# Output and down projections with the tokens on the partitions

## The chip, the cores and the metric

The kernel runs on one core of a Trainium2 chip. The metric is the time of one execution on the device in microseconds (us). A core has TensorE (matrix multiplies, PE in the profile, PEld for its weight loads), VectorE (DVE), ScalarE (ACT), GpSimd (POOL) and the DMA queues that SyncE (SP) feeds. The engines run side by side and are held together by semaphores that the program sets and waits for.

## The reference

The input `x` is 16 batches of 512 tokens with 128 features. After a layer norm, two branches read the same normalised tokens, and their results are added to `x`:

```
xn = layernorm(x)
x + attention(xn) + ffn(xn)
attention: q, k, v projections with rotary positions, 16 heads of 8, 4 kv heads,
           softmax over 512 keys, context @ Wo.T + bo
ffn:       gate = lin(xn, w_gate); y = lin(xn, w_up); lin(silu(gate) * y, w_down)
           (352 hidden features)
lin(a, w): both operands rounded in blocks of 16 to FP4 values with a scale per block, then a @ w.T
```

All of it is float32. The sum at the end is what the change is about: `context @ Wo.T`, the three chunks of the down projection (128, 128 and 96 hidden features) and the bias are all added up in one PSUM bank.

## The kernel before

One program, written out by hand for every engine, with a loop over i = -2 to 16 that each engine unrolls. In pass i the stages of several batches run beside each other: A (projections) for batch i+2, B (scores for the row maxima) for batch i+1, C (transposed scores, exponentials, context) and F (gate, up, rounding of the hidden values) for batch i, and O (down and output projections and the store) for batch i-1. So stage O runs in passes 1 to 16, in pass 16 alone.

A pass has 32 slots. TensorE goes through them in pairs, n and n+1 for even n, in the fixed order `ORDER` (line 78): `T` are transposed scores (`scoresT`, L549, two in each slot), `s` scores (`scores`, L536), `c` a context group (L561, eight narrow matmuls that run four abreast in the array), `u` the small units of `UNITS` (line 71). A unit of an even slot stands ahead of the context group, one of an odd slot behind it. The lines here are those of the listing at the end of this section.

All small units share one PSUM bank, `misc`. A unit writes it, ScalarE or VectorE takes it out (the functions called `take`), and the next unit waits for that on the semaphore `taken[...]`. `before(i)` says which unit stood last in the pass before.

The output of batch i-1 uses the slots so:

- 20, 22, 24: `hT`, four transposes each (L509) of a chunk of the hidden values, `hh`; ScalarE copies each to `hT` (L657), with the hidden feature on the partitions and 512 tokens in a row.
- 25, 26, 27 (`DOWN`): `down` (L526). Weights `wdT` are the stationary operand, 512 tokens of `hT` the moving one, so that the sum has output features on the partitions. The third chunk has one row more for the bias. Chunk 0 starts the accumulation in `misc`.
- 28: `outT` (L515), which adds `wo` times the context `ctxn` of GpSimd (L1003). It waits for `s_ctxn`. ScalarE copies the sum to `oT` (L653).
- 29: `out`, four transposes of `oT` (L518) back to tokens on the partitions. VectorE adds `x` and writes `ob` (L799), and SyncE stores it (L432).

With both operands f32, one `nc.tensor.matmul` shows in the profile as two weight loads and two matmuls; a transpose shows as one of each.

In slot 28 VectorE has the second half of `hidden_magic` (L721 and L725, 704 elements) ahead of the add to `ob`. Its main work is `maximum` (L764), one reduction over two banks of scores a slot; the scores use a ring of four banks. ScalarE's main work is the exponentials (L669), two a slot.

Of the kernel before, what the change touches and what calls it, by code (L numbers as in the profile page):

```python
# [36 lines left out]
P = 128  # L37
# [37 lines left out]
         28: ("outT", -1, 0), 29: ("out", -1, 0), 31: ("mT", 1, 1)}  # L75
# [6 lines left out]
         "gate": "F", "up": "F", "hT": "O", "outT": "O", "out": "O"}  # L82
PER = {"mT": KV, "xnT": 1, "q": 1, "qrot": 1, "k": 1, "v": 1, "xqT": 1, "gate": TT, "up": TT,
       "hT": 3, "outT": 1, "out": 1}
# [22 lines left out]
def before(i):  # L107

    if isinstance(i, int) and i < 1:
        return ("mT", 0, 1) if i == 0 else ("v", 0, 0) if i == -1 else None  # L110
    return ("mT", i, 1) if not isinstance(i, int) or i < NB else ("out", i - 2, 0)


def block_kernel(nc, x, wqT, wqrT, wkkT, wvT, woT, bq2, bk2, bv_rows, bo_row, ctx_rows, w_ffn,
                 rope_q, rope_k, eye, q_scr, k_scr, d_scr, out):
    ctx = ExitStack()
    with ctx:
# [75 lines left out]
        oT = sb("oT", [P, S])  # L193
# [74 lines left out]
        s_held_sp = sem("waits_of_sync")  # L268
        s_held_pool = sem("waits_of_gpsimd")
# [13 lines left out]
        def bank(kind, b):  # L283

            if isinstance(b, int) and b == 0 and kind in ("qrot", "k", "v"):
                return {"qrot": cps, "k": scT[:, 0, :], "v": scT[:, 1, :]}[kind]
            return misc

        def last_batch(b):
            return isinstance(b, int) and b == NB - 1  # L290
# [5 lines left out]
        counted = {}  # L296

        def held(eng, s, v):


            eng.wait_ge(s, v)
            if not isinstance(v, int) and eng in counted:
                eng.sem_inc(counted[eng], 1)

        def gate(eng, s, v):

            if not (isinstance(v, int) and v <= 0):
                held(eng, s, v)

        def past(b):  # L310

            return not isinstance(b, int) or b >= 2
# [24 lines left out]
        def gather_sums(sp, b, gp):  # L337

            held(sp, s_ctx, 2 * b + gp + 1)
# [8 lines left out]
        def _(sp):  # L348
            counted[sp] = s_held_sp
# [10 lines left out]
            held(sp, s_ones, 7)  # L360

            def load_max(b, par, g):

                held(sp, taken["mT"], b * KV + g + 1)
                sp.dma_start(Q[KC:KM, par, GH * g:GH * g + GH, :], mrow[:, :]).then_inc(s_m[g], 16)
# [8 lines left out]
            def store_q(b, j):  # L374
                held(sp, s_qp, 3 * b + j + 1)
                sp.dma_start(q_scr[:, j, :, :], qp[:, j, :]).then_inc(s_qw, 16)

            def store_k(b, j):
                held(sp, s_kp, 3 * b + j + 1)
                sp.dma_start(bass.AP(tensor=k_scr.tensor, offset=j * 32 * S,  # L380
                                     ap=[[P, TT], [S, 32], [1, P]]),
                             kp[:, j, :]).then_inc(s_kw, 16)

            def load_q(b, par, g):
                if g == 0:
                    held(sp, s_qw, 3 * 16 * (b + 1))
                gate(sp, s_scT, TILES * (b - 2) + 16 * (g + 1) if past(b) else 0)

                sp.dma_start(Q[0:KC, par, GH * g:GH * g + GH, :],
                             repeated(q_scr, g * 3 * 32 * S, 24, GH * S, GH * S)).then_inc(s_q[g], 16)  # L390

            def body(i, par, st):
                if "O" in st:
                    gather_sums(sp, i - 1, 1)
                if "C" in st:
                    load_max(i, par, 2)
                if "O" in st:
                    held(sp, s_drec, i)
# [3 lines left out]
                    held(sp, s_dw, 2 * 16 * i)  # L402
                    gate(sp, s_ctxn, i - 1)
                    sp.dma_start(rep[:, :], repeated(d_scr, 0, 16, S, S, inner=HD)).then_inc(s_rep, 16)
                if "A" in st:
                    for half in range(2):
                        gate(sp, s_k[half], 3 * 16 * (i + 2))
                    for j in range(3):
                        store_k(i + 2, j)
                    for g in range(KV):  # L410
                        gate(sp, s_q[g], 16 * (i + 2))
                    for j in range(3):
                        store_q(i + 2, j)
                if "C" in st:
                    load_max(i, par, 3)
                if "A" in st:
                    load_q(i + 2, par, 0)
                    if "S" not in st:
                        load_q(i + 2, par, 1)
                    held(sp, s_kw, 3 * 16 * (i + 3))  # L420
                    load_k(i + 2, par, 0)
                    if "S" in st:
                        load_q(i + 2, par, 1)
                if "C" in st:
                    gather_sums(sp, i, 0)
                if "B" in st:
                    load_max(i + 1, 1 - par, 0)
                if "A" in st:
                    load_q(i + 2, par, 2)
                if "O" in st:  # L430
                    held(sp, taken["out"], i)
# [8 lines left out]
            held(sp, s_out, 16 * NB)  # L440
# [3 lines left out]
        def _(pe):  # L444
# [15 lines left out]
            def unit(u, par):  # L460
# [15 lines left out]
                if kind == "k":  # L476
                    pe.wait_ge(taken["xnT"], b + 1)
                    if isinstance(b, int) and b == 0:
                        pe.wait_ge(s_w, 16 * 9)
# [87 lines left out]
            def body(i, par, st):  # L567
# [34 lines left out]
        def _(act):  # L602
# [26 lines left out]
            def take(u):  # L629
# [42 lines left out]
            def body(i, par, st):  # L672
                us = units(i, st)
                for n in range(SLOTS):
# [5 lines left out]
                    if n in us and us[n][0] in ("mT", "xnT", "xqT", "gate", "up", "hT", "outT"):  # L680
# [215 lines left out]
        def _(pool):  # L896
            counted[pool] = s_held_pool

# [5 lines left out]
            held(pool, s_ones, 3)  # L904
# [8 lines left out]
            def split(src, res, parts, s_step, n, s_part):  # L913


                for j in range(3):
# [3 lines left out]
                    if j < 2:  # L920
                        held(pool, s_part, 3 * n + j + 1)
                        nc.gpsimd.tensor_tensor(res, src if j == 0 else res, parts(j),  # L922
                                                ALU.subtract).then_inc(s_step, 1)
                        held(pool, s_step, 2 * n + j + 1)

            def split_max(b, g):
                n = KV * b + g
                held(pool, s_max, 32 * b + 8 * g + 8)
# [3 lines left out]
            def split_q(b):  # L932
                held(pool, taken["qrot"], b + 1)
                nc.gpsimd.tensor_tensor(qs[:, :], qc[:, :], qs[:, :], ALU.add).then_inc(s_qadd0, 1)
                held(pool, s_qadd0, b + 1)
# [3 lines left out]
            def split_k(b):  # L939
                held(pool, taken["k"], b + 1)  # L940
                nc.gpsimd.tensor_tensor(kres[:, :], kk[:, 0, :], kk[:, 1, :], ALU.add).then_inc(s_kadd, 1)
                held(pool, s_kadd, b + 1)
# [6 lines left out]
            def rounding(v, mag, st, s_t, k, s_q):  # L949

                nc.gpsimd.tensor_tensor(v, v, mag, ALU.add).then_inc(s_t, 1)  # L951
                held(pool, s_t, 2 * k + 1)
                nc.gpsimd.tensor_tensor(v, v, mag, ALU.subtract).then_inc(s_t, 1)  # L953
                held(pool, s_t, 2 * k + 2)
                nc.gpsimd.tensor_tensor(blocks(v), blocks(v), each(st[:, 1, :]), ALU.mult).then_inc(s_q, 1)  # L955

            def hidden(b, k, par):
                held(pool, s_u, TT * b + k + 1)
                held(pool, taken["up"], TT * b + k + 1)
# [11 lines left out]
            def quotient_h(b, j, par):  # L971
                v, _, st4, k = half(b, j, par)
                held(pool, s_hr, k + 1)
                quotient(v, st4, s_hv)

            def rounding_h(b, j, par):
                v, mag, st4, k = half(b, j, par)
                held(pool, s_hm, k + 1)
                rounding(v, mag, st4, s_ht, k, s_hq)

            def place_v(b, par):

                held(pool, taken["v"], b + 1)
# [7 lines left out]
            def mask_context(b, gp):  # L991

                held(pool, s_ctx, 2 * b + gp + 1)
# [3 lines left out]
            def divide_context(b):  # L997
                held(pool, s_cm, 2 * b + 2)
                gate(pool, ready["outT"], b)
                nc.gpsimd.tensor_tensor(ctxn[:, :], cm[:, 0, :], cm[:, 1, :], ALU.add).then_inc(s_cmerge, 1)  # L1000
                held(pool, s_cmerge, b + 1)
                held(pool, s_rep, 16 * (b + 1))
                nc.gpsimd.tensor_tensor(ctxn[:, :], ctxn[:, :], rep[:, :], ALU.mult).then_inc(s_ctxn, 1)  # L1003

            def body(i, par, st):
# [14 lines left out]
                if "B" in st:  # L1020
                    held(pool, s_xr, i + 2)
                    held(pool, ready["xnT"], i + 2)
# [7 lines left out]
                if "B" in st:  # L1030
                    split_max(i + 1, 0)
                    held(pool, s_xm, i + 2)
# [15 lines left out]
            def prepare():  # L1048

                held(pool, s_wlate, 16 * 3)  # L1050
                held(pool, s_wq, 3)
                nc.gpsimd.tensor_tensor(blocks(wf), blocks(wf), each(wst[:, 3, :]),
                                        ALU.mult).then_inc(s_wq, 1)
                held(pool, s_wq, 6)
                nc.gpsimd.tensor_tensor(wf, wf, wmag, ALU.add).then_inc(s_wq, 1)
                held(pool, s_wq, 7)
                nc.gpsimd.tensor_tensor(wf, wf, wmag, ALU.subtract).then_inc(s_wq, 1)
                held(pool, s_wq, 8)
# [67 lines left out]
```

## Time and profile before

| | us |
|---|---|
| median of 3 runs (1076.69 to 1078.6) | 1077.65 |
| the profiled execution | 1079.08 |
| its span, first to last instruction | 1077.3 |
| TensorE busy | 1011.0 (94%) |
| VectorE busy | 870.2 (81%) |
| ScalarE busy | 707.8 (66%) |
| GpSimd busy | 614.6 (57%) |
| mean granted TensorE clock | 0.960 |

The busy time of TensorE counts matmuls whose modelled ends overlap, so a busy engine is not one at its peak. The time between two starts is the better measure of what a group of matmuls takes. The chain of waits is the work that ended last, followed back from the last instruction. The clock is a share of full speed (2.4 GHz): 1.00, or 0.50 (1.2 GHz).

### The profile page before, as it was taken

The page shows a single profiled execution, that of the slowest core. Times are in us where ns is not written, and L with a number is a line of the kernel's source. Part 1 is how long each engine was busy: PE and PEld are TensorE (multiplying, and loading weights), DVE is VectorE, ACT ScalarE, POOL GpSimd, SP SyncE. Part 2 cuts the span into 40 slices and gives each one's busy share as a digit, 9 for nine tenths or more (in the row PEclk, how much of TensorE's full clock was granted, in tenths as well). Part 3 has the DMA queues.
Part 4 walks back from the last instruction along what each step waited for, and adds up shares of the span by engine and source line. Part 5 has one row for each costly group of instructions (what it writes and reads, how often), then busy time and mean ns, then how long its engine had stood idle before and what let it go on. Part 6 is the DMA issues. An engine that isn't in the chain of part 4 may idle for free.

```text
span 1077.3 us, 16198 instructions
## 1 busy us (share of the span) xinstructions
PE 1011.0 (94%) x5385; PEld 353.8 (33%) x5385; DVE 870.2 (81%) x1209; ACT 707.8 (66%) x1385; POOL 614.6 (57%) x913
## 2 busy tenths in 40 slices
PE   2389999999999999999999999999999999999995
PEld 1123333333333333333333333333333333333232
DVE  5997989887888889798887989888888978888430
ACT  0006786776767776676777677676777767677692
POOL 5351847557483846647484755748385574746361
PEclk9557999999999999999999999999999999999898
DMA  6110111111111111101111111111111110110000
GB/s 228 61 43 34 43 42 39 53 29 52 33 56 39 42 46 31 54 29 54 43 48 37 39 55 29 56 33 55 40 38 49 31 50 33 55 40 3 11 14 31
DMA packets 36805, 48.53 MB, mean 45 GB/s; under 512 B 16497, under 2 KB 23410, under 8 KB 36722
## 3 DMA queue, kind: packets, MB, share of 16 engines
q1 hardware_dynamic: 34562, 43.56, 12.1%
q10 hardware_dynamic: 2160, 3.93, 1.0%
q8 instruction: 43, 0.70, 0.3%
q14 instruction: 40, 0.33, 0.1%
HBM read 33.59 MB, written 12.58 MB: 43 GB/s over the span
## 4 chain that ended last, share of the span: by engine, by line
PE 80%; DVE 12%; issue 2%; DMA 2%; ACT 2%; SPq 1%; POOL 1%; POOLq 0%; DVEq 0%
PE cps L561 21%; PE scT L549 18%; PE sc L536 18%; DVE negm L764 8%; PE misc L501 6%; PE misc L526 4%; PE misc L509 2%; PE misc L473 2%; DVE gt L794 1%; PE misc L515 1%; PE misc L475 1%; PE sc L549 1%; ACT probs L669 1%; PE misc L488 1%; PE misc L518 1%
## 5 line engine op out<-in xcount | busy, mean ns | idle before, releaser
L764 DVE TENSOR_REDUCE negm<-sc 128x2 f32<-128x1024 f32 x512 | 605.6, 1212 | 128.1 <-PE sc L536 125.8
L669 ACT ACTIVATE probs<-scT 128x512 f32<-128x512 f32 x960 | 521.5, 595 | 221.0 <-PE scT L549 216.3
L536 PE MATMUL sc<-K,Q 72*128 72x512 bf16 x1024 | 359.3, 394 | 36.3 <-DMA K<-k_scr 17.9
L549 PE MATMUL scT<-Q,K 75*128 75x512 bf16 x960 | 366.6, 384 | 2.5 <-ACT probs L669 2.5
L561 PE MATMUL cps<-probs,V 128*32 128x512 f32 x2048 | 274.5, 608 | 0.5 <-ACT probs L669 0.5
L549 PEld LDWEIGHTS scT<-Q,K 75*128 75x128 bf16 x960 | 94.4, 98 | 249.8 <-ACT probs L669 176.3
L962 POOL TENSOR_TENSOR hh<-gt,up 128x352 f32<-128x352 f32 x64 | 59.5, 930 | 168.9 <-ACT up L650 106.6
L536 PEld LDWEIGHTS sc<-K,Q 72*128 72x128 bf16 x1024 | 99.6, 99 | 152.6 <-DVE negm L764 55.5
L951 POOL TENSOR_TENSOR hh<-hh,hmag 128x704 f32<-128x704 f32 x32 | 53.7, 1678 | 83.5 <-DVE hmag L725 83.5
L947 POOL TENSOR_TENSOR hh<-hh,hst 128x704 f32<-128x704 f32 x32 | 44.3, 1385 | 59.4 <-DVE hst L821 59.4
L561 PEld LDWEIGHTS cps<-probs,V 128*32 128x32 f32 x2048 | 40.4, 108 | 107.8 <-ACT probs L669 81.0
L953 POOL TENSOR_TENSOR hh<-hh,hmag 128x704 f32<-128x704 f32 x32 | 53.6, 1675 | 2.5
L526 PE MATMUL misc<-hT,wdT 128*128 128x512 f32 (+1 forms) x96 | 52.0, 626 | 0.7 <-ACT hT L657 0.7
L794 DVE SCALAR_TENSOR_TENSOR gt<-th,gs 128x352 f32<-128x352 f32 x64 | 42.2, 659 | 9.6 <-ACT th L662 9.6
L501 PE MATMUL misc<-wgT,xqT 128*128 128x352 f32 x128 | 49.0, 464 | 0.0
L501 PE MATMUL misc<-wuT,xqT 128*128 128x352 f32 x128 | 48.4, 459 | 0.0
L638 ACT COPY mrow<-misc 48x128 bf16<-48x128 bf16 x64 | 16.5, 258 | 45.3 <-PE misc L464 33.2
L955 POOL TENSOR_TENSOR hh<-hh,hst 128x704 f32<-128x704 f32 x32 | 44.5, 1391 | 2.5
L922 POOL TENSOR_TENSOR qs<-qs,qp 128x512 f32<-128x512 f32 x32 | 37.6, 1176 | 2.7
L669 ACT ACTIVATE probs<-sc 128x512 f32<-128x512 f32 x64 | 33.4, 602 | 6.2 <-PE sc L549 6.2
L917 POOL TENSOR_SCALAR qp<-qs 128x512 bf16<-128x512 f32 x48 | 32.6, 679 | 4.2
L994 POOL TENSOR_SCALAR cm<-craw,rows 128x512 f32<-128x512 f32 x32 | 22.1, 691 | 22.2 <-DVE craw L808 22.2
(114 smaller groups left out, 1036.0 us busy)
## 6 DMA issues: line engine op xcount, KB each, us to landing
Q<-q_scr SPq DMA_DIRECT2D x64, 288.0 KB
q_scr<-qp SPq DMA_DIRECT2D x48, 128.0 KB
K<-k_scr SPq DMA_DIRECT2D x96, 48.0 KB
rep<-d_scr SPq DMA_DIRECT2D x16, 256.0 KB, 3.4
out<-ob SPq DMA_DIRECT2D x16, 256.0 KB, 2.0
x_all<-x ACTq DMA_DIRECT2D x15, 256.0 KB, 7.1
k_scr<-kp SPq DMA_DIRECT2D x48, 32.0 KB
Q<-mrow SPq DMA_DIRECT2D x64, 12.0 KB
```

The source lines that it names most:

```text
L501: return nc.tensor.matmul(misc[:, 0:FF], xqT[:, k * P:k * P + P], (wgT if kind == "gate" else wuT)[:, :], start=True, stop=True)
L526: nc.tensor.matmul(misc[:, :], wdT[0:n, c, :], hT[0:n, c, :], start=c == 0, stop=False)
L536: nc.tensor.matmul(sc[:, q % NS, :], Q[0:KC, par, h, t * P:t * P + P], K[0:KC, par, h // GH, :], start=True, stop=True).then_inc(s_sc, 1)
L549: nc.tensor.matmul(transposed(b, e), K[0:KM, par, g, c * P:c * P + P], Q[0:KM, par, GH * g + j, :], start=True, stop=True).then_inc(s_scT, 1)
L561: last = nc.tensor.matmul(cps[32 * j:32 * j + 32, :], V[:, par, c, g, :], probs[:, (4 * m + j) % NP, :], start=m % 8 == 0, stop=m % 8 == 7 ...
L669: nc.scalar.activation(probs[:, e % NP, :], transposed(b, e), ACT.Exp, scale=SCALE).then_inc(s_exp, 1)
L764: nc.vector.tensor_reduce(negm[:, g, col:col + 2], sc[:, q % NS:q % NS + 2, :], AX.X, ALU.max, negate=True).then_inc(s_max, 1)
L794: nc.vector.scalar_tensor_tensor(gt[:, k % 2, :], th[:, k % 2, :], 1.0, gs[:, k % 2, :], ALU.add, ALU.mult).then_inc(s_u, 1)
L951: nc.gpsimd.tensor_tensor(v, v, mag, ALU.add).then_inc(s_t, 1)
L953: nc.gpsimd.tensor_tensor(v, v, mag, ALU.subtract).then_inc(s_t, 1)
L955: nc.gpsimd.tensor_tensor(blocks(v), blocks(v), each(st[:, 1, :]), ALU.mult).then_inc(s_q, 1)
L962: nc.gpsimd.tensor_tensor(hh[:, par, k, :], gt[:, k % 2, :], up[:, k % 2, :], ALU.mult).then_inc(s_h, 1)
```

## The change

The down chunks and the output projection swap their operands. Stationary is now a tile of 128 tokens (of `hT` or `ctxn`), moving are the 128 columns of `wdT` or `wo`, so each needs four matmuls, one for each quarter of `misc`, and the sum has the tokens on the partitions as `ob` does. The unit `outT`, the copy to `oT` and the four transposes are gone; `out` in slot 29 is now the output projection. Waits that named `outT` name `out`. Helper code that only counted waits is cleared away (`held` becomes `wait_ge`), with nothing issued differently.

```diff
-         28: ("outT", -1, 0), 29: ("out", -1, 0), 31: ("mT", 1, 1)}
+         29: ("out", -1, 0), 31: ("mT", 1, 1)}
...
-        oT = sb("oT", [P, S])
...
-                if kind == "outT":
-
-                    pe.wait_ge(s_ctxn, b + 1)
-                    return nc.tensor.matmul(misc[:, :], wo[:, :], ctxn[:, :], start=False, stop=True)
-
+                pe.wait_ge(s_ctxn, b + 1)
                 for t in range(TT):
-                    last = nc.tensor.transpose(misc[:, t * P:t * P + P], oT[:, t * P:t * P + P],
-                                               ident[:, :])
+                    last = nc.tensor.matmul(misc[:, t * P:t * P + P], ctxn[:, t * P:t * P + P], wo[:, :],
+                                            start=False, stop=t == TT - 1)
                 return last
 
             def down(b, c):
 
                 n = BROW + 1 if c == 2 else FCH[c][1]
                 pe.wait_ge(taken["hT"], 3 * b + c + 1)
-                nc.tensor.matmul(misc[:, :], wdT[0:n, c, :], hT[0:n, c, :], start=c == 0, stop=False)
+                for t in range(TT):
+                    nc.tensor.matmul(misc[:, t * P:t * P + P], hT[0:n, c, t * P:t * P + P],
+                                     wdT[0:n, c, :], start=c == 0 and t == 0, stop=False)
...
-                            if prev and u[0] != "outT" and bank(u[0], u[1]) is misc:
+                            if prev and u[0] != "out" and bank(u[0], u[1]) is misc:
                                 pe.wait_ge(taken[prev[0]], nth(prev))
...
-                elif kind == "outT":
+                elif kind == "hT":
                     gate(act, ready["out"], b)
-                    nc.scalar.copy(oT[:, :], misc[:, :]).then_inc(taken[kind], 1)
-                elif kind == "hT":
-                    gate(act, ready["outT"], b)
                     n = FCH[k][1]
                     nc.scalar.copy(hT[0:n, k, :], misc[0:n, :]).then_inc(taken[kind], 1)
...
             def divide_context(b):
-                held(pool, s_cm, 2 * b + 2)
-                gate(pool, ready["outT"], b)
+                pool.wait_ge(s_cm, 2 * b + 2)
+                gate(pool, ready["out"], b)
```

## Rows read from the trace of the kernel before

**Rows 1.** The page, part 1: busy us (share of the span) xinstructions.
```profile
PE 1011.0 (94%) x5385; PEld 353.8 (33%) x5385; DVE 870.2 (81%) x1209; ACT 707.8 (66%) x1385; POOL 614.6 (57%) x913
```
**Rows 2.** Stretches: length, busy (xcount) of PE, PEld, DVE, ACT, POOL, then PEclk.
```profile
502.00:563.00 61.00, 60.31 (x336) 21.37 (x334) 52.02 (x67) 43.84 (x86) 36.77 (x56) 1.00 0.13 43
```
**Rows 3.** Chain of waits: its shares (page), and where TensorE leads again in a pass.
```profile
PE 80%; DVE 12%; issue 2%; DMA 2%; ACT 2%; SPq 1%; POOL 1%; POOLq 0%; DVEq 0%
...
554.28 0.39 PE sc L536
```
**Rows 4.** Timeline of TensorE, down chunks (start us, us, instruction, xcount), and L526's durations.
```profile
504.41 1.02 PE L526 MATMUL misc<-hT,wdT 128*128 128x512 f32 x2
505.36 1.06 PE L561 MATMUL cps<-probs,V 128*32 128x512 f32 x8
...
L526 PE MATMUL misc<-hT,wdT x96: 591/593/697, 192.9 to 1064.8; 128*128 128x512 f32 x64, 97*128 97x512 f32 x32
...
568.11 1.12 PE L526 MATMUL misc<-hT,wdT 97*128 97x512 f32 x2
569.08 0.38 PE L549 MATMUL scT<-Q,K 75*128 75x512 bf16 x1
```
**Rows 5.** The v unit behind a context group: its loads, and the matmul after it.
```profile
483.92 0.38 PE L549 MATMUL scT<-Q,K 75*128 75x512 bf16 x1
...
483.01 0.97 PEld L488 LDWEIGHTS misc<-wv,xnT 128*128 128x128 f32 x8 [0.84 <-ACT up L650]
...
L488 PEld LDWEIGHTS misc<-wv,xnT x8: 186/192/192, 483.0 to 483.8; 128*128 128x128 f32 x8
```
**Rows 6.** A gate unit ahead of a context group.
```profile
519.60 0.76 PE L501 MATMUL misc<-wgT,xqT 128*128 128x352 f32 x2
520.29 1.07 PE L561 MATMUL cps<-probs,V 128*32 128x512 f32 x8
```
**Rows 7.** Timeline of TensorE, slots 28 and 29, then slot 30.
```profile
570.63 0.39 PE L549 MATMUL scT<-Q,K 75*128 75x512 bf16 x1
...
571.81 1.06 PE L561 MATMUL cps<-probs,V 128*32 128x512 f32 x8
572.81 0.66 PE L518 MATMUL misc<-ident,oT 128*128 128x128 f32 x4
573.30 0.38 PE L549 MATMUL scT<-Q,K 75*128 75x512 bf16 x1
...
574.86 0.39 PE L549 MATMUL scT<-Q,K 75*128 75x512 bf16 x1
575.18 1.07 PE L561 MATMUL cps<-probs,V 128*32 128x512 f32 x8
```
**Rows 8.** Waits: us in total, times, longest.
```profile
PE misc L518 <- ACT oT L653: 0.7, 1, 0.7
```
**Rows 9.** Timeline of VectorE, slots 28 to 31 (idle before and its releaser in brackets).
```profile
573.50 0.69 DVE L799 TENSOR_TENSOR ob<-misc,x_all 128x512 f32<-128x512 f32 x1
...
574.38 2.35 DVE L764 TENSOR_REDUCE negm<-sc 128x2 f32<-128x1024 f32 x2 [0.18 <-PE sc L536]
...
577.32 2.35 DVE L764 TENSOR_REDUCE negm<-sc 128x2 f32<-128x1024 f32 x2 [0.59 <-PE sc L536]
```
**Rows 10.** Chain of waits in the last two passes (start us, us, what).
```profile
1012.61 1.87 PE cps L561 x8
...
1069.07 2.09 PE misc L515 x2
...
1071.18 0.59 ACT oT L653
...
1071.82 1.13 PE misc L518 x4
```
**Rows 11.** Table of stretches near the end.
```profile
1010.00:1015.00 5.00, 5.00 (x18) 1.66 (x18) 0.45 (x1) 2.66 (x5) 0.00 (x0) 0.50 0.00 0
1070.00:1075.00 5.00, 2.26 (x6) 0.72 (x4) 0.69 (x1) 0.58 (x1) 0.00 (x0) 0.50 0.10 36
```

More of the change, by code:

```diff
@@ L81 @@
 STAGE = {"mT": "B", "xnT": "A", "q": "A", "qrot": "A", "k": "A", "v": "A", "xqT": "F",
-         "gate": "F", "up": "F", "hT": "O", "outT": "O", "out": "O"}
+         "gate": "F", "up": "F", "hT": "O", "out": "O"}
 PER = {"mT": KV, "xnT": 1, "q": 1, "qrot": 1, "k": 1, "v": 1, "xqT": 1, "gate": TT, "up": TT,
-       "hT": 3, "outT": 1, "out": 1}
+       "hT": 3, "out": 1}
 def stages(i):
@@ L107, in before @@
 def before(i):
-    if isinstance(i, int) and i < 1:
-        return ("mT", 0, 1) if i == 0 else ("v", 0, 0) if i == -1 else None
-    return ("mT", i, 1) if not isinstance(i, int) or i < NB else ("out", i - 2, 0)
+    if i < 0:
+        return ("v", 0, 0) if i == -1 else None
+    return ("mT", i, 1) if i < NB else ("out", i - 2, 0)
 def block_kernel(nc, x, wqT, wqrT, wkkT, wvT, woT, bq2, bk2, bv_rows, bo_row, ctx_rows, w_ffn,
@@ L283, in bank @@
         def bank(kind, b):
-            if isinstance(b, int) and b == 0 and kind in ("qrot", "k", "v"):
+            if b == 0 and kind in ("qrot", "k", "v"):
                 return {"qrot": cps, "k": scT[:, 0, :], "v": scT[:, 1, :]}[kind]
@@ L289, in last_batch @@
         def last_batch(b):
-            return isinstance(b, int) and b == NB - 1
+            return b == NB - 1
         def transposed(b, e):
             return sc[:, e % NS, :] if last_batch(b) else scT[:, e % 2, :]
[L296 to L303, printed above, removed]
         def gate(eng, s, v):
[L307 to L312, printed above, removed]
+            if v > 0:
+                eng.wait_ge(s, v)
         def nth(unit):
@@ L337, in gather_sums @@
         def gather_sums(sp, b, gp):
-            held(sp, s_ctx, 2 * b + gp + 1)
+            sp.wait_ge(s_ctx, 2 * b + gp + 1)
             gate(sp, s_drec, b)
@@ L348, in _ @@
         def _(sp):
-            counted[sp] = s_held_sp
             load_x(sp, 0)
@@ L385, in load_q @@
                 if g == 0:
-                    held(sp, s_qw, 3 * 16 * (b + 1))
-                gate(sp, s_scT, TILES * (b - 2) + 16 * (g + 1) if past(b) else 0)
+                    sp.wait_ge(s_qw, 3 * 16 * (b + 1))
+                gate(sp, s_scT, TILES * (b - 2) + 16 * (g + 1))
                 sp.dma_start(Q[0:KC, par, GH * g:GH * g + GH, :],
@@ L397, in body @@
                 if "O" in st:
-                    held(sp, s_drec, i)
+                    sp.wait_ge(s_drec, i)
                     gate(sp, s_rep, 16 * (i - 1))
@@ L401, in body @@
                         sp.dma_start(d_scr[:, gp, :], drec[64 * gp:64 * gp + 64, :]).then_inc(s_dw, 16)
-                    held(sp, s_dw, 2 * 16 * i)
+                    sp.wait_ge(s_dw, 2 * 16 * i)
                     gate(sp, s_ctxn, i - 1)
@@ L419, in body @@
                         load_q(i + 2, par, 1)
-                    held(sp, s_kw, 3 * 16 * (i + 3))
+                    sp.wait_ge(s_kw, 3 * 16 * (i + 3))
                     load_k(i + 2, par, 0)
@@ L430, in body @@
                 if "O" in st:
-                    held(sp, taken["out"], i)
+                    sp.wait_ge(taken["out"], i)
                     sp.dma_start(out[i - 1], ob[:, :]).then_inc(s_out, 16)
@@ L439, in _ @@
             iterate(sp, body)
-            held(sp, s_out, 16 * NB)
+            sp.wait_ge(s_out, 16 * NB)
         @block.tensor
@@ L477, in unit @@
                     pe.wait_ge(taken["xnT"], b + 1)
-                    if isinstance(b, int) and b == 0:
+                    if b == 0:
                         pe.wait_ge(s_w, 16 * 9)
@@ L679, in body @@
                         exponential(i, 2 * n + 1)
-                    if n in us and us[n][0] in ("mT", "xnT", "xqT", "gate", "up", "hT", "outT"):
+                    if n in us and us[n][0] in ("mT", "xnT", "xqT", "gate", "up", "hT"):
                         take(us[n])
@@ L903, in _ @@
             nc.gpsimd.memset(V[:], 0.0).then_inc(s_ones, 1)
-            held(pool, s_ones, 3)
+            pool.wait_ge(s_ones, 3)
             for g in range(KV):
@@ L939, in split_k @@
             def split_k(b):
-                held(pool, taken["k"], b + 1)
+                pool.wait_ge(taken["k"], b + 1)
                 nc.gpsimd.tensor_tensor(kres[:, :], kk[:, 0, :], kk[:, 1, :], ALU.add).then_inc(s_kadd, 1)
-                held(pool, s_kadd, b + 1)
+                pool.wait_ge(s_kadd, b + 1)
                 gate(pool, s_kw, 3 * 16 * b)
@@ L972, in quotient_h @@
                 v, _, st4, k = half(b, j, par)
-                held(pool, s_hr, k + 1)
+                pool.wait_ge(s_hr, k + 1)
                 quotient(v, st4, s_hv)
@@ L991, in mask_context @@
             def mask_context(b, gp):
-                held(pool, s_ctx, 2 * b + gp + 1)
+                pool.wait_ge(s_ctx, 2 * b + gp + 1)
                 nc.gpsimd.tensor_scalar(cm[:, gp, :], craw[:, gp, :], rows[:, gp:gp + 1], 0.0,
@@ L1020, in body @@
                 if "B" in st:
-                    held(pool, s_xr, i + 2)
-                    held(pool, ready["xnT"], i + 2)
+                    pool.wait_ge(s_xr, i + 2)
+                    pool.wait_ge(ready["xnT"], i + 2)
                     quotient(flat(1 - par), xst, s_xv)
@@ L1031, in body @@
                     split_max(i + 1, 0)
-                    held(pool, s_xm, i + 2)
+                    pool.wait_ge(s_xm, i + 2)
                     rounding(flat(1 - par), xmag[:, :], xst, s_xt, i + 1, s_xq)
```

47 lines of the change are left out of this document (22 added, 25 removed).

## The prediction

> **What bounds the kernel now.** The views were read in this order: the page's busy shares, the chain of waits, a table of stretches, the engine timelines of two slots, the waits, and the tail. TensorE is busy for 94% of the span, VectorE 81%, ScalarE 66%, GpSimd 57% [rows 1]. Busy shares alone decide nothing, so the second look is at the chain: 80% of it is TensorE. A stretch of 61 us in the steady state, nearly one pass of the loop, has 60.3 us of TensorE, 52 of VectorE, 43.8 of ScalarE and 36.8 of GpSimd, at clock 1.00 [rows 2]. Inside such a pass the chain runs over VectorE for some 16 us, until 554.28, and over TensorE for nearly all the rest [rows 3]; the slots of the change, 24 to 29, come at 563 to 574, in the TensorE part. What TensorE saves or spends there therefore moves the end, as long as no other engine takes over.
>
> **The columns are conserved, the instructions are not.** An f32 matmul is issued as two weight-load and matmul pairs: one line of 512 columns shows x2, the two matmuls 0.43 us apart (1.02 in all less 0.59 for one) [rows 4]. So 128 columns stream in 0.43/4 = 0.107 us. A chunk of the down projection goes from 2 pairs (one stationary weight tile, 512 moving columns) to 8 pairs (four stationary token tiles, 128 moving columns each): 8 x 0.107 is the same 0.86 us of streaming, but 8 weight loads instead of 2, each hidden only behind 0.107 us.
>
> The nearest row is the v unit: 8 pairs, f32 128x128 stationary, 32 moving columns. Its loads take 0.97 us in all; less 0.19 for the last one, 7 intervals of 0.111 us [rows 5]. The load is what sets that rhythm, because 32 columns stream in 0.027 us. With 128 columns, if load k+1 runs beside matmul k, each interval is the larger of 0.111 and 0.107, so 0.111 us. That they do run side by side is what other rows show: the two 352-column matmuls of a gate unit start at 519.60, the next group at 520.29, which is 0.69 us for 2 x 0.107 x 352/128 = 0.59 us of streaming and the same 0.1 us ahead of a context group as elsewhere, with no room for the second load [rows 6].
>
> What speaks against it is a rule of the Trainium skill, TensorE: Matmul & The Clock Gate, Part 3, "What overlaps and what doesn't": a weight load overlaps with running matmuls only where their row groups differ. Here every load and matmul uses all rows, so by that rule nothing would be hidden. Rows 6 contradict it for 352 columns; no row shows a full f32 load beside 128 f32 columns. The result that it would give is the first rival.
>
> **Down projection: +0.09 us a pass.** Places behind a context group (slots 25 and 27) show their first load in the open. Old: 568.11 to the next matmul at 569.08, 0.97 us (0.96 to 0.97 in both). New: the v unit takes 0.91 (483.01 to 483.92) [rows 5] and its last matmul is 0.107 - 0.027 = 0.08 longer: 0.99. That is +0.03 each. The place ahead of a context group (slot 26): old 504.41 to 505.36, 0.95 us, of which 0.86 streams and 0.09 is the gap ahead of the context group [rows 4]; new 7 x 0.111 + 0.107 + 0.09 = 0.98, +0.03. Three chunks: +0.09.
>
> **Output projection: -0.36 us a pass.** Slot 28 loses its matmul: from the scoresT before it to the context group it is 1.18 us with it (570.63 to 571.81) and 0.32 us without, as slot 30 shows (574.86 to 575.18): -0.86 [rows 7]. Slot 29, behind the context group, loses four transposes (572.81 to 573.30, 0.49) and gains an 8-pair group of 0.99: +0.50. Sum -0.36. Together -0.27 us a pass.
>
> **What lies beside.** The copy to `oT` (0.59 us of ScalarE in the tail [rows 10], x16) goes. TensorE's transposes waited for it only once in 16 passes, 0.7 us, in the tail [rows 8]; the context group between them hid it elsewhere. I count nothing for it in the loop. The wait on `s_ctxn` moves from slot 28 to slot 29: in the loop nothing held TensorE at the old place (its matmul starts 0.23 us after the scoresT ahead of it, 571.81 less 0.95 against 570.63 [rows 7], a plain step), so it won't at a later one. Behind it in TensorE's queue stand scoresT 58 and the scores after. No DMA is moved; the store of `ob` still follows the same add.
>
> VectorE needs a look, since slot 28 shrinks by 0.36 us. It does the two steps of `hmag`, the add to `ob` from 573.50 to 574.19, and then waits 0.18 us for the scores [rows 9]. The transposes ended at 572.81 + 0.66 = 573.47 [rows 7]. With the new group the sum is ready near 573.1 and the add still starts at 573.50, behind `hmag`. So VectorE now starts the next reduction at 574.19 and not near 574.0 when the scores come. Those two reductions end near 576.55, and the scores that need their banks come near 576.9; the next idle time, 0.59 us at 577.32, shrinks to about 0.4. The lag dies out, and the 0.27 us pass through.
>
> In the 16 us where VectorE leads, its queue is full from work that TensorE released earlier; it moves with TensorE. The pass has output work in i = 1 to 15, so the loop gives 15 x 0.27 = 4.0 us.
>
> **The tail, -1.7 us.** The last batch has its output chain in the open: outT 2.09, copy 0.59, transposes 1.13, with the gaps 3.88 us from 1069.07 to 1071.82 + 1.13 = 1072.95 [rows 10], at half clock (0.50 over 1070 to 1075) [rows 11]. The new group streams the same columns as the old matmul, 2.09 us, plus 8 x 0.004 x 2 us for loads a little longer than their matmuls: 2.15. That saves 1.7 us. The last batch's down matmuls start by 1064.8 [rows 4], over 4 us before the output matmul at 1069.07, which waits for the inverses to come by DMA: they count nothing.
>
> **Sum.** 4.0 + 1.7 = 5.7 us. The profiled execution took 1079.08 us (span 1077.3), so 1073.4; it is 1.4 us above the median 1077.65, so the forecast is 1077.65 - 5.7 = 1071.9 us, -0.5%.
>
> **Bounds of the unknown.** The price of a pair is the one unknown. From below: a group costs what the v unit does, its last matmul hidden: 0.91 behind a context group, 0.90 ahead of one. Down -0.17, output 0.91 - 0.49 - 0.86 = -0.44, -0.6 a pass, -9 in the loop, -1.8 in the tail: 1077.65 - 10.8 = 1066.9. From above: nothing is hidden, 0.107 + 0.107 = 0.214 a pair. I take 0.111, since the v row is a load of exactly this form and rows 6 show the overlap.
>
> **Rivals.**
> 1. *Loads don't hide behind 128 columns* (slower; slots 25 to 29 of each pass). A group is 8 x 0.214 = 1.71 us: three down chunks +2.24, output 1.71 - 0.49 - 0.86 = +0.36, +2.6 a pass, +39 over 15; the tail -0.3 (16 half-clock streams of 0.213 and 0.2 = 3.6 against 3.88). 1116 us. It decides from a pair of 0.120 us on: 32 pairs x 0.009 eat the 0.27. For it: no row with 128 f32 columns. Against: rows 6. 8%.
> 2. *A dearer handover*: both streams are nearly equal, and each may wait for the other a little. At 0.125 us a pair it is 32 x 0.014 = +0.45, +0.18 a pass, +2.7 in all, less 1.6 in the tail: 1078.7. 8%.
> 3. *VectorE or the exponentials become the bound*: the loop's gain is given back as their idle time; the tail stays: 1075.9. For: VectorE's slack in slot 29 falls from 0.18 to nothing. Against: 0.59 us idle right after [rows 9]. 8%.
> 4. *The clock changes beside*: the granted clock is 0.50 over 1010 to 1015, after VectorE's last reductions held TensorE [rows 11]. The chain there pays 1.87 us for a context group [rows 10] that takes 1.00 at full clock [rows 7], so 5 us at half clock lose 2.5, with their edges about 3. If the dip doesn't come back when everything runs 4 us earlier, 1069; another dip would cost as much, 1075. 12% and 4%.
> 5. *The change does nothing in the loop but reorder*, as if the transposes and copy had been free, and the down chunks are dearer by the 0.09: about 1077.3. Against: rows 7 price them on the chain. 2%.
>
> **How the numbers follow.** Forecast 58%, rivals as above. What can be told from no change is 0.2%, 2.2 us. Faster by more than that (under 1075.5): the forecast, rival 4's both signs, 0.74, and a hundredth for values of rival 2 near 0.115: 0.75. Within: rivals 3, 5 and most of 2: 0.15. Slower: rival 1 and the rest of 2: 0.10. The range 1066.8 to 1077.0 holds the forecast, rivals 3 and 4 and the bound from below; out are rivals 1, 2 and 5. The forecast's own range is 1070 to 1074.
>
> **What would show it.** The down lines with x8 pairs a chunk, from first start to next group 0.99 behind and 0.98 ahead of a context group; weight loads 0.111 apart; the out line 0.99, no `oT`; slot 28 from scoresT to context 0.32; VectorE's idle time in slot 30 about 0.4; the tail from `ctxn` to `ob` 2.15. Wrong if the pairs lie over 0.120 us apart, or if the chain in slots 28 to 31 turns to VectorE.

## The result and the profile after

The changed kernel takes 1072.59 us (median of 11 runs, 1070.67 to 1076.49), the kernel before, run beside it, 1079.02 us (11 runs, 1076.69 to 1081.19). The ratio is 0.9947 with a 95% interval of 0.9933 to 0.996: 5.7 us less, between 4.3 and 7.2 (the two medians themselves lie 6.4 apart). The forecast was 5.7 us less and 1071.9 us. A second set of 12 runs gave 0.9952 (0.9932 to 0.9973), so 5.2 us less.

The page of the changed kernel first, its parts 1 and 4. They answer to [rows 1] and [rows 3].

```profile
span 1069.8 us, 16807 instructions
PE 1003.3 (94%) x5705; PEld 385.6 (36%) x5705; DVE 867.7 (81%) x1209; ACT 698.3 (65%) x1369; POOL 614.8 (57%) x913
...
PE 79%; DVE 12%; issue 2%; DMA 2%; ACT 2%; SPq 1%; POOL 1%; POOLq 0%; DVEq 0%
```

TensorE has 320 pairs of weight load and matmul more (16 batches times 20: three chunks of +6, output +2), ScalarE 16 copies less (x1385 to x1369). No other engine has taken TensorE's place in the chain. Shares of busy time show nothing of the gain: 94% before and after.

The places that changed are seen in TensorE's timeline (start us, us, instruction, xcount), slots 24 to 31 of one steady pass. It answers to [rows 4] and [rows 7].

```profile
560.81 1.16 PE L506 MATMUL misc<-wdT,hT 128*128 128x128 f32 x8
561.80 0.38 PE L530 MATMUL scT<-Q,K 75*128 75x512 bf16 x1
...
563.59 1.06 PE L506 MATMUL misc<-wdT,hT 128*128 128x128 f32 x8
564.58 1.07 PE L542 MATMUL cps<-probs,V 128*32 128x512 f32 x8
...
568.12 0.39 PE L530 MATMUL scT<-Q,K 75*128 75x512 bf16 x1
568.45 1.06 PE L542 MATMUL cps<-probs,V 128*32 128x512 f32 x8
569.44 1.16 PE L497 MATMUL misc<-wo,ctxn 128*128 128x128 f32 x8
570.43 0.38 PE L530 MATMUL scT<-Q,K 75*128 75x512 bf16 x1
```

Start to next start is what counts. Behind a context group a down chunk takes 561.80 - 560.81 = 0.99 us (0.97 before), ahead of one 564.58 - 563.59 = 0.99 (0.95 before); the forecast said 0.99 and 0.98. Slot 28 is empty, 568.12 to 568.45 = 0.33 us from the transposed scores to the context group (1.18 before, 0.32 forecast). The output group takes 0.99 us.

The weight loads of the first of these groups, two rows that show the rhythm (first load 560.81, the other seven from 560.92, the last 0.19 long):

```profile
560.81 0.97 PEld L506 LDWEIGHTS misc<-wdT,hT 128*128 128x128 f32 x8 [0.84 <-ACT hT L635]
...
560.92 0.86 PEld L506 LDWEIGHTS misc<-wdT,hT 128*128 128x128 f32 x7
```

(0.97 - 0.19)/7 = 0.111 us a pair, exactly that of the v unit in [rows 5], though a matmul now streams four times as many columns. The Trainium skill, TensorE: Matmul & The Clock Gate, section "LDWEIGHTS (loading the stationary operand)", gives a load its columns over 1.2 in ns, which makes an estimate of 107 ns for 128 columns. The first load, in the open from 560.81 to 560.92, took 0.11 us, and the interval is 0.111, so both agree with it within 0.004 us.

VectorE in the same slots, which answers to [rows 9]:

```profile
570.47 0.53 DVE L703 TENSOR_SCALAR hmag<-hmag 128x704 f32<-128x704 f32 x1
570.91 0.68 DVE L777 TENSOR_TENSOR ob<-misc,x_all 128x512 f32<-128x512 f32 x1
571.51 2.36 DVE L742 TENSOR_REDUCE negm<-sc 128x2 f32<-128x1024 f32 x2
574.46 2.36 DVE L742 TENSOR_REDUCE negm<-sc 128x2 f32<-128x1024 f32 x2 [0.59 <-PE sc L517]
```

The 0.18 us of idle time after the add is gone, but the 0.59 us of slot 30 are all still there, where 0.4 was expected.

### The profile page after: what moved, and what is told of

It is laid out like the page before. It is cut to its first block, busy times and chain, and to the rows that moved or that the text cites. A ratio compares the mean times of both kernels' runs of the same rounds, so it can differ in the third digit from the quotient of the medians.

```text
span 1069.8 us, 16807 instructions
## 1 busy us (share of the span) xinstructions
PE 1003.3 (94%) x5705; PEld 385.6 (36%) x5705; DVE 867.7 (81%) x1209; ACT 698.3 (65%) x1369; POOL 614.8 (57%) x913
## 4 chain that ended last, share of the span: by engine, by line
PE 79%; DVE 12%; issue 2%; DMA 2%; ACT 2%; SPq 1%; POOL 1%; POOLq 0%; DVEq 0%
PE cps L542 21%; PE scT L530 18%; PE sc L517 18%; DVE negm L742 8%; PE misc L484 6%; PE misc L506 4%; PE misc L492 2%; PE misc L456 2%; PE misc L497 2%; DVE gt L772 1%; PE sc L530 1%; ACT probs L647 1%; PE misc L458 1%; PE misc L471 1%; PE misc L447 1%
## 5 line engine op out<-in xcount | busy, mean ns | idle before, releaser
L506 PEld LDWEIGHTS misc<-wdT,hT 128*128 128x128 f32 (+1 forms) x384 | 47.7, 192 | 26.6 <-ACT hT L635 13.5
L506 PE MATMUL misc<-wdT,hT 128*128 128x128 f32 (+1 forms) x384 | 53.5, 283 | 0.7 <-ACT hT L635 0.7
```

Of the source, the lines that this page charges most:

```text
L506: nc.tensor.matmul(misc[:, t * P:t * P + P], hT[0:n, c, t * P:t * P + P], wdT[0:n, c, :], start=c == 0 and t == 0, stop=False)
```

## Where the 7.5 us between the two traces are

The two profiled executions differ by 1077.3 - 1069.8 = 7.5 us, more than the 5.7 of the ratio. To see which part is the change's, take the start of the first transposed scores of each pass from TensorE's timeline, worked out for both:

| stretch | before | after | difference |
|---|---|---|---|
| start to pass i = 1 | 145.26 | 144.23 | -1.0 |
| passes 1 to 13, each | 61.75 to 61.76 | 61.49 to 61.50 | -0.26 each, -3.4 |
| pass 14 | 61.82 | 63.18 | +1.4 |
| pass 15 to the tail's output group | 59.17 | 57.47 | -1.7 |
| that group to the add | 3.90 | 1.19 | -2.7 |

The steady passes are alike to 0.01 us, so -0.26 a pass is sharp. By slot pairs (time between the first transposed scores of one pair and the next, median of 12 passes) it is +0.032 in 24, +0.065 in 26, -0.358 in 28 and within 0.003 in the thirteen others.

Pass 15 has the -0.26 of the change, too, so the loop gives 15 x 0.26 = 3.9 us. In the tail 1.8 us are the change's, as shown below. Most of the rest is the clock: 1.6 us the wrong way in pass 14; 1.3 us in pass 15, where 6.8 us at half clock had become 3.4 us; 0.9 us in the tail. The 1.0 us at the start stays without a cause: over all the traces here the first steady pass begins between 144.1 and 146.9 us, whichever form the output has.

Pass 14 first. The table of stretches (length, busy of PE, PEld, DVE, ACT, POOL, then PEclk), first before and then after. Each has the 5 us ahead of the same context group, which starts at 967.4 in the one and at 963.0 in the other, and what follows:

```profile
962.40:967.40 5.00, 3.75 (x23) 1.02 (x25) 4.93 (x9) 2.72 (x6) 1.98 (x2) 1.00 0.17 54
967.40:972.40 5.00, 5.00 (x30) 1.51 (x30) 4.07 (x8) 3.96 (x9) 0.09 (x1) 1.00 0.02 3
```

```profile
958.00:963.00 5.00, 3.75 (x23) 1.02 (x25) 4.93 (x9) 2.72 (x6) 1.98 (x2) 1.00 0.15 52
963.00:966.40 3.40, 3.40 (x12) 0.71 (x13) 1.15 (x2) 1.39 (x4) 0.00 (x0) 0.50 0.00 0
```

In this pass no projections are left, and VectorE holds TensorE for longer than elsewhere. In both, TensorE was busy for 3.75 of the 5 us, with the same 23 instructions, and every other engine did the same to 0.01 us. Before, it kept 1.00, so 2.4 GHz. After, the granted clock went to half, 1.2 GHz, for the next 3.4 us, and the context group there took 1.86 us instead of 1.00. Its chain, from the wait ahead of it:

```profile
957.38 1.00 issue
...
963.00 1.86 PE cps L542 x8
```

The same idle time thus had no price in one execution and 1.6 us in another (63.18 against 61.5 or 61.6; where no dip comes, pass 14 is 0.04 to 0.07 us longer than a steady pass). In a second trace of the changed kernel the dip lasted 6.8 us and the pass 64.15 us, so it cost 2.6. At the end it went the other way: in the tail the changed kernel's first trace has the output group at full clock. The chains of the tail (start us, us, what), which answer to [rows 10], of the first trace of the changed kernel, and of a second one from another execution:

```profile
1064.30 1.17 PE misc L497 x8
1065.47 0.02 issue
1065.49 0.69 DVE ob L777
```

```profile
1066.96 2.09 PE misc L497 x8
1069.05 0.02 issue
1069.07 0.69 DVE ob L777
```

At half clock the group takes 2.09 us, where the forecast said 2.15, and the tail is 3.90 - 2.11 = 1.8 us shorter, like with like; in the first trace 2.7, of which 0.9 is the clock. With the loop's 3.9 the change is worth 5.7 us at equal clocks. Of the 7.5 us between the two traces that leaves 1.8 us of clock, start and one transfer (the reload of the inverses in the tail, 0.2 us shorter).

## Experiments

All pass lengths here are worked out in the way just described.

| kernel | pass us | slots 24 | 26 | 28 | 30 | ratio to before |
|---|---|---|---|---|---|---|
| before | 61.75 | 4.23 | 4.70 | 4.23 | 3.16 | |
| changed | 61.49 | +0.03 | +0.065 | -0.36 | 0 | 0.9947 (0.9933 to 0.996) |
| down chunks alone | 61.87 | +0.03 | +0.06 | 0 | 0 | 0.9993 (0.9978 to 1.0008) |
| output alone | 61.40 | 0 | 0 | -0.36 | 0 | 0.9919 (0.9904 to 0.9934) |
| cut to 256 columns | 61.78 | +0.005 | +0.01 | +0.005 | 0 | one run |
| cut to 128 | 61.90 | +0.03 | +0.065 | +0.03 | 0 | 0.9998 (0.9985 to 1.0011) |
| cut to 64 | 65.25 | +0.87 | +1.745 | +0.87 | 0 | one run |
| copy twice | 62.00 | 0 | 0 | +0.24 | 0 | 1.0055 (1.0033 to 1.0076) |

A slot pair where VectorE leads (18) differs by up to 0.03 us between executions (0.018 between two of the same kernel); it makes a part of the pass lengths.

### The two halves of the change, each by itself

The down chunks alone, on the kernel before:

```diff
-                nc.tensor.matmul(misc[:, :], wdT[0:n, c, :], hT[0:n, c, :], start=c == 0, stop=False)
+                for t in range(TT):
+                    nc.tensor.matmul(misc[:, t * P:t * P + P], hT[0:n, c, t * P:t * P + P],
+                                     wdT[0:n, c, :], start=c == 0 and t == 0, stop=False)
```

> The kernel before with only the down chunks in the new form; the output projection, the copy and the transposes are the old ones, so the sum it stores is not the reference's. Theory (a pair of weight load and matmul costs the larger of a load, 0.111 us, and the stream, and the first load is in the open behind a context group): slot pair 24 +0.03 us, slot pair 26 +0.065, all others 0; a pass 61.85 instead of 61.75; 15 passes +1.4 us, tail 0; ratio 1.001. Rival 1 (the loads don't hide): +0.75 a chunk, +2.2 a pass, +34 us. Rival 2 (what the changed kernel lost in the slots 24 to 27 belongs to the missing outT, not to the chunks): 0.

A pass of 61.87 us, +0.032 and +0.064 in the two slot pairs, nothing in 28; 1078.29 us, ratio 0.9993. The price lies where the theory put it, rival 1 is off by a factor of twenty, and rival 2 had nothing there. The total doesn't show this price: its interval, -2.4 to +0.9 us, even leaves out the +1.4 us that the slot pairs give. The trace shows where such a sum can go: its loop is longer, but near the end it has 3.4 us at half clock where the kernel before had 6.8, and its tail lasts 3.30 us instead of 3.90, since the clock fell only in the middle of `outT`. Whether that holds for the other executions isn't shown.

The output alone, on the changed kernel:

```diff
-                for t in range(TT):
-                    nc.tensor.matmul(misc[:, t * P:t * P + P], hT[0:n, c, t * P:t * P + P],
-                                     wdT[0:n, c, :], start=c == 0 and t == 0, stop=False)
+                nc.tensor.matmul(misc[:, :], wdT[0:n, c, :], hT[0:n, c, :], start=c == 0, stop=False)
```

> The changed kernel with the old down chunks (weights stationary, 512 moving columns), so the sum it stores is not the reference's. Theory: slot pair 28 shortens by 0.36 us (-0.86 for the matmul, +0.50 for eight pairs in place of four transposes), slots 24 to 27 as before; a pass 61.39; 15 passes -5.4 us, the tail -1.7 at half clock or -2.7 at full clock; together -7.1 to -8.1, ratio 0.993. Rival (VectorE takes the place in slot 28 when more is saved): less than 0.30 us a pass, and idle time of VectorE in slot 30 under 0.5 instead of 0.59.

-0.358 us in slot pair 28, nothing elsewhere in the pass, 61.40 us; 1070.84 us, ratio 0.9919. The halves add: +0.10 and -0.36 make the -0.26 of the change. (Apart from each other both halves give a wrong sum, since the two must leave it in the same orientation.)

### What a pair costs

Does the price hang on the swap of operands or on the cutting? The kernel before with its old orientation, cut:

```diff
-                nc.tensor.matmul(misc[:, :], wdT[0:n, c, :], hT[0:n, c, :], start=c == 0, stop=False)
+                for t in range(S // 128):
+                    nc.tensor.matmul(misc[:, t * 128:t * 128 + 128], wdT[0:n, c, :],
+                                     hT[0:n, c, t * 128:t * 128 + 128], start=c == 0 and t == 0, stop=False)
```

and `outT` in the same way; 256 and 64 in place of 128 in the two others.

> The kernel before with its old orientation (weights stationary, tokens moving) and each down chunk and outT cut into four matmuls of 128 columns; copy and transposes stay. Theory (number of pairs and columns alone set the price): +0.03 in slot pair 24, +0.065 in 26, +0.03 in 28; +0.125 a pass, 15 passes +1.9 us, ratio 1.002. Rival (the price is that of token tiles as the stationary operand, which differ from pair to pair, while here the same weights are loaded again): 0 to +0.02 a pass, weight loads closer than 0.111 us.

+0.033, +0.065 and +0.031: the same as with swapped operands. (Here, too, the interval of the total, -1.6 to +1.2 us, leaves out the +1.9 us of the slot pairs.) Loading the same weights again is no cheaper than loading new tiles.

> As the kernel cut to 128 columns, with eight matmuls of 64 columns each: 16 pairs for each down chunk and outT, streams of 0.053 us. Theory (interval is the larger of load and stream): loads stay 0.111 apart, a group takes 0.109 + 15 x 0.112 + 0.053 = 1.84 us behind a context group instead of 0.96, and 1.82 ahead of one instead of 0.95: 4 x 0.87 = +3.5 a pass, +52 us, about 1131. Rival a (load and stream lie one behind the other in part, and 128 columns only happened to be even): 0.111 + 0.053 = 0.164 a pair, +6.7 a pass, +100 us. Rival b (a load gets shorter where the stream is short, since they contend): under 0.10 a pair, under +2.7 a pass.

1134.79 us, a pass of 65.25, +3.5. Weight loads and the group ahead of a context group:

```profile
584.29 1.86 PEld L531 LDWEIGHTS misc<-hT,wdT 128*128 128x128 f32 x16 [0.84 <-ACT hT L663]
...
587.91 1.90 PE L531 MATMUL misc<-hT,wdT 128*128 128x64 f32 x16
589.74 1.06 PE L567 MATMUL cps<-probs,V 128*32 128x512 f32 x8
```

(1.86 - 0.19)/15 = 0.111 us again, and 589.74 - 587.91 = 1.83 for the group, as the larger of load and stream has it (1.82). A sum of both, 0.164 a pair, would be 2.7.

> The kernel before in its old orientation with each down chunk and outT cut into two matmuls of 256 columns: 4 pairs, streams of 0.213 us, twice a load. Theory (larger of load and stream): only the small step between two matmuls is added, under 0.01 us a group, a pass 61.75 to 61.80. Rival (each further pair costs a fixed time whatever its columns, as 0.03/6 = 0.005 us in the cut to 128): two more pairs, +0.01 a group, +0.04 a pass.

61.78 us, +0.005 a group; 1078.66 us. That is two more pairs at 0.0025 us each, half of what the rival said (0.02 instead of 0.04 us a pass) and under the 0.01 of the theory. So the whole series fits one rule: at 512 and 256 columns the loads are hidden, at 128 the load is just the longer one (0.111 against 0.107), at 64 it is twice as long as the stream and sets everything. What the 0.0025 us are made of isn't shown.

### The copy and VectorE's slack

```diff
+                    nc.scalar.copy(spare[:, :], misc[:, :])
                     nc.scalar.copy(oT[:, :], misc[:, :]).then_inc(taken[kind], 1)
```

> The kernel before with one more ScalarE copy of the sum (0.585 us) ahead of the copy to oT, into a spare tile. Theory (in the loop the copy lies under the context group, which takes 0.99 us; ScalarE's queue has room): the copy then ends 0.6 us later, near the end of the context group, so 0 to 0.3 us a pass in slot pair 28, and 0.6 us in the tail; under 5 us in all. If the copy were on the path in the loop (rival: the removed copy brought part of the gain), +0.59 a pass, +9.4 us.

+0.24 us in slot pair 28; 1083.36 us, ratio 1.0055. First the copy and the transposes' loads in the kernel before, then both copies, the loads and the transposes here:

```profile
571.92 0.58 ACT L653 COPY oT<-misc 128x512 f32<-128x512 f32 x1 [0.25 <-PE misc L515]
572.81 0.42 PEld L518 LDWEIGHTS misc<-ident,oT 128*128 128x128 f32 x4 [0.84 <-ACT oT L653]
```

```profile
510.22 0.59 ACT L654 COPY spare<-misc 128x512 f32<-128x512 f32 x1 [0.25 <-PE misc L516]
510.70 0.59 ACT L655 COPY oT<-misc 128x512 f32<-128x512 f32 x1
511.34 0.42 PEld L519 LDWEIGHTS misc<-ident,oT 128*128 128x128 f32 x4 [1.07 <-ACT oT L655]
511.35 0.66 PE L519 MATMUL misc<-ident,oT 128*128 128x128 f32 x4 [0.17 <-ACT oT L655]
```

TensorE's row has a wait of 0.17 us that the single copy never caused in the loop. (The load's row names the copy both times; with the single copy that was no wait, since the copy had ended 0.30 us before.) The second copy starts 0.48 us behind the first, not 0.59, since the two overlap. With the single copy the loads start at 572.81 and the copy ends at 571.92 + 0.58, 0.30 us earlier by the unrounded times; here the distance is 0.05 us (511.34 against 510.70 + 0.59): 0.25 us of the 0.48 lay in the cover that the context group gives, 0.24 show. So the first copy had 0.25 us to spare, and taking it away brought nothing in the loop. The rise of the median, 5.3 us, is more than 15 x 0.24 + 0.5 = 4.1; this trace, too, has 3.4 us at half clock in pass 14 (63.65 us instead of 61.99).

The same for VectorE, on the changed kernel:

```diff
+                    nc.vector.tensor_tensor(spare[:, :], misc[:, :],
+                                            x_all[:, bass.ds(TT * b, TT), :].rearrange("p t c -> p (t c)"),
+                                            ALU.add)
                     nc.vector.tensor_tensor(ob[:, :], misc[:, :],
```

> The changed kernel with VectorE's add of the sum and x done twice in slot 29, the first time into a spare tile (+0.60 us of VectorE a pass). Theory (VectorE has slack here: it was idle 0.59 us in slot 30 and the scores have a ring of four banks): the idle time of slot 30 falls from 0.59 to near 0 and a pass costs 0 to 0.1 us more, under 1.5 us in all, besides 0.6 in the tail. Rival (VectorE bounds this place already, so each of its 0.60 us shows): +9 us.

This one I missed: a pass takes 61.72 us, +0.26 in slot pair 30 and -0.045 in 0, so +0.22 where 0 to 0.1 was expected (1076.07 us, ratio to the kernel before 0.997, 0.9952 to 0.9988). VectorE and TensorE from the add on:

```profile
573.27 0.68 DVE L781 TENSOR_TENSOR ob<-misc,x_all 128x512 f32<-128x512 f32 x1
...
573.87 4.70 DVE L743 TENSOR_REDUCE negm<-sc 128x2 f32<-128x1024 f32 x4
...
576.27 0.11 PEld L518 LDWEIGHTS sc<-K,Q 72*128 72x128 bf16 x2 [0.59 <-DVE negm L743]
```

Four reductions in a row, no idle time left, and the scores wait for the second one. Of 0.60 us, 0.38 were slack. The 0.59 us of idle time is not the slack: the reductions of slot 30 wait for scores, but those scores in turn wait for a bank that an earlier reduction frees, and that limit comes first (the 0.59 us <-DVE in the last row). The rival would have had +0.60.

### Two versions that follow from it

If only the first load behind a context group is exposed, units should stand ahead of it. First the output projection in the empty slot 28:

```diff
-         29: ("out", -1, 0), 31: ("mT", 1, 1)}
+         28: ("out", -1, 0), 31: ("mT", 1, 1)}
...
                     if n % 2 and n in us and us[n][0] != "gate":
                         take(us[n])
+                    if n == 29 and n - 1 in us:
+                        take(us[n - 1])
```

> The changed kernel with the output projection in slot 28 (ahead of the context group) instead of 29 (behind it); VectorE's add stays in slot 29. Theory (a load hides only behind a matmul of the same shape, and the first load behind a context group lies in the open, 0.107 us): -0.10 us in slot pair 28, 61.39 a pass, -1.5 us against the changed kernel; tail the same. Rival (the wait for the context or for chunk 2 of the down projection now holds TensorE, or VectorE's reductions come late): 0 or worse, with a wait in front of the output group.

-0.09 us in slot pair 28, 61.42 a pass. The output group in its new place:

```profile
567.92 0.39 PE L530 MATMUL scT<-Q,K 75*128 75x512 bf16 x1
567.92 1.09 PEld L497 LDWEIGHTS misc<-wo,ctxn 128*128 128x128 f32 x8
568.15 1.06 PE L497 MATMUL misc<-wo,ctxn 128*128 128x128 f32 x8
569.14 1.07 PE L542 MATMUL cps<-probs,V 128*32 128x512 f32 x8
570.13 0.39 PE L530 MATMUL scT<-Q,K 75*128 75x512 bf16 x1
570.36 0.38 PE L517 MATMUL sc<-K,Q 72*128 72x512 bf16 x1
```

The first load now runs beside the transposed scores, 0.23 us ahead of its matmul. So "of the same shape" in the theory is wrong: a bf16 matmul of 75 rows hides an f32 load of 128 rows. Behind the context group stand transposed scores now, and they lose only 0.01 us there (0.226 us to the next start, 0.218 elsewhere), where the f32 group lost 0.10; the difference is the gain.

1070.84 us, ratio to the kernel before 0.9911 (0.9887 to 0.9935), beside 0.9952 for the changed kernel in the same set (1074.76 us, 12 runs). What the passes explain is 15 x 0.09 = 1.4 us of the 3.9 between the medians. This trace has no stretch of half clock in pass 14 (61.45 us), while both of the changed kernel have one (63.18 and 64.15); it fits, but one trace says nothing on the other executions, and what makes up the other 2.5 us stays open.

> The changed kernel once more, beside the next ones. Theory: passes of 61.49 us as in its first trace; in other executions only stretches of half clock differ, at the start, near the last scores and in the tail, each of them worth 1 to 3 us. Expected ratio 0.9947 of the kernel before.

Passes of 61.50 us, as expected. The 12 runs fall into 1071.1 to 1072.2 and 1073.7 to 1077.5; the profiled one, of the upper group, has 6.8 us at half clock in pass 14 and again 6.8 after the last scores.

Then all down chunks ahead of the context group of slot 26 as well:

```diff
-DOWN = (25, 26, 27)
+DOWN = (26,)
...
-                            if n + k == DOWN[0]:
-                                pe.wait_ge(taken[prev[0]], nth(prev))
-                            down(i - 1, DOWN.index(n + k))
+                            pe.wait_ge(taken[prev[0]], nth(prev))
+                            for c in range(3):
+                                down(i - 1, c)
```

> As the kernel before this one, with all three down chunks (24 pairs) in slot 26 ahead of the context group. Theory: two more exposed loads go, 0.03 + 0.09 in slots 24 to 27 for each of two chunks at 0.107 less the handovers: -0.2 us a pass, 61.2 a pass, -4.5 us against the changed kernel in all. Rival (2.7 us of TensorE without scores starve VectorE and ScalarE, which then are late): part of it comes back as waits for VectorE or the exponentials in slots 26 to 28, 61.4 or more a pass.

61.23 us a pass, -0.26 against the changed kernel and -0.18 against the version with only `out` moved: -0.985 in slot pair 24, +0.802 in 26. Chain of that trace:

```profile
562.51 2.68 PE misc L506 x24
565.20 0.99 PE cps L542 x8
...
568.08 0.89 PE misc L497 x8
```

24 pairs in 2.68 us are 0.112 each, with nothing added at the two seams. No wait came in: VectorE's idle time ahead of the reductions there is 2.79 us, where it was 2.34 us, and it still has them done in time. 1069.36 us (1067.64 to 1070.25, 5 runs), ratio 0.9899 (0.9873 to 0.9925): the lowest of all, though its interval overlaps that of the version before it. The two moves give the loop 0.26 us a pass, as much again as the change did.

## Why the prediction was right

Its steps, one by one:

- *The bound.* The chain named TensorE for the slots of the change, and the output half alone passed its 0.358 us whole into the pass.
- *The price of a pair.* 0.111 us from the v unit held for 128 and for 64 columns. Rival 1 is refuted for this form, all rows in use and f32: a pair takes 0.111 us where load and stream one behind the other would take 0.214 (0.164 at 64 columns). With it goes, for this form, the rule of the Trainium skill that loads overlap only with other row groups (TensorE: Matmul & The Clock Gate, Part 3, "What overlaps and what doesn't"). Rival 2 (0.125) is refuted by the same row. One working in rival 1 is short: 8 x (0.213 + 0.2) is 3.3, not 3.6, for the streams of the tail alone; it moves nothing in the 1116 us.
- *Down +0.09, output -0.36.* Measured +0.097 and -0.358 by slot pairs.
- *The copy counted at nothing.* Shown: it had 0.25 us to spare, so taking it away frees nothing in the loop.
- *VectorE.* The claim that it doesn't take over held, the working was wrong in two ways. I let the add wait for `hmag` to end at 573.50; it overlaps the end of its forerunner (570.47 + 0.53 is after 570.91), so it started 0.09 us earlier. No lag arose at all: the next reduction starts 1.08 us behind the transposed scores of slot 30 both before (574.38 against 573.30) and after (571.51 against 570.43). And I took the idle time of slot 30 for slack; the slack is 0.38 us. Both sizes were too small to matter here.
- *The tail.* 2.15 us at half clock, measured 2.09: the loads cost nothing extra there. That the group might run at full clock was not in the sum; it takes 0.9 us less in such an execution, which is the clock and not the change.
- *Clock.* Rival 4 was set up as one stretch of half clock that goes or comes, 3 us either way. The traces show that it isn't one: the half-clock stretch near 1010 stayed (3.4 or 6.8 us), a new one came in pass 14 in both traces of the changed kernel, none in the one before (but one in that of the kernel before with the copy twice, too). Some go and some come; that they about cancelled in this comparison is argued from single traces, not shown.

That the sum agrees with the total to 0.1 us is partly luck. The mechanism is shown by the slot pairs and the tail, 3.9 + 1.8 = 5.7. But the total is that only if the stretches of half clock average out, its interval is 3 us wide, the second set gives 5.2, and for other versions passes and total (in us) don't agree so well: down chunks alone +1.4 against -0.8, cut to 128 +1.9 against -0.2, and the output group moved ahead of the context group, against the changed kernel, -1.4 against -3.9.

## What to carry to other kernels

Swapping the operands of a matmul to get its result in the wanted orientation keeps the streamed columns, and multiplies the weight loads; as long as the stream of each piece is as long as a load (here 0.107 against 0.111 us), it costs nearly nothing, and below that each piece costs a load. So count pairs by the larger of the two, take both durations from rows of the same type, and put such groups where their first load can hide. And price an edit by the length of a steady pass, which here was the same to 0.03 us between executions, while the total of ten runs left out 1.4 us that the slot pairs had.

## What the runs showed of the hardware that was not expected

- Behind the context group, whose matmuls are column-tiled (128*32, four abreast), the first f32 load of 128 columns is in the open in every steady pass (0.11 us), while transposed scores in bf16 lose 0.01 us there; ahead of it there is a gap of 0.09 us. Moving one f32 group of 8 pairs from behind to ahead was worth 0.09 us, moving three chunks' pairs together 0.18.
- A cut costs 0.0025 us a pair while the stream is the longer part (256 columns), and 0.005 at 128.
- Two ScalarE copies of 0.59 us in a row start 0.48 us apart, two VectorE adds of 0.68 us start 0.60 apart: what one more instruction costs is the distance of the starts.
- The granted clock fell to half at one place of pass 14 in both traces of the changed kernel and stayed at 1.00 at the same place of the kernel before, though TensorE had done the same work in the same 3.75 of the 5 us ahead of it. What decides between them stays open; none of these runs varied it on purpose.
